# High and low part of x in one 512-column matmul for the products P2, P7 and P3 too

## What was changed

For every batch but the first, P2, P7 and P3 become paired as well (the last batch's P2 stays as it was). Their 16 high-weight matmuls of 256 columns become 8 of 512. For P2 and P3 ScalarE seeds the left half with the kept sum and the right half with zeros, later copies the right half into y, and VectorE adds the left half to it. For P7 ScalarE copies the right half into `nu`, VectorE adds the left half there, and the two subtractions read `nu` instead of the bank.

```diff
 def paired(g):
 
-    return UNIT[g][0] > 0 and UNIT[g][2] in ("P1", "P6", "P5", "P4")
+    return UNIT[g][0] > 0 and not (UNIT[g][0] == LAST and UNIT[g][2] == "P2")
...
+        def c_seeded(g):
+
+            b, j, kind = UNIT[g]
+            return y_of(b, j)[:, 0 if kind == "P2" else 2, :]
...
             def copy_right(g):
 
                 act.wait_ge(unit_done, g + 3)
-                copy(home(g), right_bank(g)).then_inc(right_copied, 1)
+                if kind_of(g) in SEEDED:
+                    copy(seeded_home(g), right_bank(g)).then_inc(right_copied, 1)
+                elif kind_of(g) == "P7":
+                    if UNIT[g][1] > 0:
+                        act.wait_ge(evicted, EVICTED[place(UNIT[g][0], UNIT[g][1] - 1, "P7")])
+                    copy(nu[:, :], right_bank(g)).then_inc(right_copied, 1)
+                else:
+                    copy(home(g), right_bank(g)).then_inc(right_copied, 1)
...
                 bank_released(g)
-                copy(bank(g), (q11 if kind == "P2" else q12)[:, at(j)]).then_inc(seeded, 1)
-
-            def evict_seeded(g):
+                kept_sum = (q11 if kind == "P2" else q12)[:, at(j)]
+                if paired(g):
+                    act.wait_ge(zero_ready, 1)
+                    copy(right_bank(g), zero[:, :].to_broadcast([P, HALF_TOK]))
+                copy(bank(g), kept_sum).then_inc(seeded, 1)
...
-                    if kind_of(g - 1) in SEEDED:
+                    if kind_of(g - 1) in SEEDED and not paired(g - 1):
                         evict_seeded(g - 1)
...
                 dve.wait_ge(unit_done, g + 3)
                 if kind == "P7":
+                    product_ = bank(g)
+                    if b > 0:
+                        dve.wait_ge(right_copied, RIGHT_NO[g])
+                        add(nu[:, :], bank(g), nu[:, :]).then_inc(evicted, 1)
+                        dve.wait_ge(evicted, FREED[g])
+                        product_ = nu[:, :]
                     y_home(b, b > 0, j)
-                    sub(c_tile(b, j, 3), bank(g), q12[:, at(j)]).then_inc(evicted, 1)
-                    sub(c_tile(b, j, 1), q21[:, at(j)], bank(g)).then_inc(evicted, 1)
+                    sub(c_tile(b, j, 3), product_, q12[:, at(j)]).then_inc(evicted, 1)
+                    sub(c_tile(b, j, 1), q21[:, at(j)], product_).then_inc(evicted, 1)
+                elif kind in SEEDED:
+                    dve.wait_ge(right_copied, RIGHT_NO[g])
+                    add(c_seeded(g), bank(g), c_seeded(g)).then_inc(seed_evicted, 1)
...
-                    if kind_of(g - 1) == "P7" or (UNIT[g - 1][0] == 0 and kind_of(g - 1) in ("P6", "P4")):
+                    if UNIT[g - 1][0] == 0 and kind_of(g - 1) in ("P6", "P4", "P7"):
                         evict(g - 1)
```

More of the change, by code:

```diff
@@ L129 @@
 HOME_OF = {"P1": 0, "P4": 1, "P5": 2}
-EVICTED, SEED_NO, RIGHT_NO, P1_NO, NU_NO = {}, {}, {}, {}, {}
+EVICTED, FREED, SEED_NO, RIGHT_NO, P1_NO, NU_NO = {}, {}, {}, {}, {}, {}
 counted = 0
@@ L139 @@
     elif kind == "P7":
-        EVICTED[g] = counted + 2
-        counted += 2
+        FREED[g], EVICTED[g] = counted + (1 if b > 0 else 2), counted + (3 if b > 0 else 2)
+        counted = EVICTED[g]
     if kind in SEEDED:
@@ L145 @@
         P1_NO[g] = len(P1_NO) + 1
-    if paired(g) and kind in HOME_OF:
+    if paired(g) and kind != "P6":
         RIGHT_NO[g] = len(RIGHT_NO) + 1
@@ L283, in low_rank_chain @@
         eye = sb("eye", P, f32)
+        zero = sb("zero", 1, f32)
         tb = [ps(f"tb{i}") for i in range(4)]
@@ L296, in low_rank_chain @@
         tail_stored = sem("tail_stored")
-        ones_ready, eye_ready = sem("ones_ready"), sem("eye_ready")
+        ones_ready, eye_ready, zero_ready = sem("ones_ready"), sem("eye_ready"), sem("zero_ready")
         warm_ready = sem("warm_ready")
@@ L579, in bank_released @@
                     elif held in EVICTED:
-                        act.wait_ge(evicted, EVICTED[held])
+                        act.wait_ge(evicted, FREED.get(held, EVICTED[held]))
                     else:
@@ L613, in seed, with seeded_home @@
                 bank_released(g)
-                copy(bank(g), (q11 if kind == "P2" else q12)[:, at(j)]).then_inc(seeded, 1)
-            def evict_seeded(g):
+                kept_sum = (q11 if kind == "P2" else q12)[:, at(j)]
[3 more added lines that the diff above has]
+                copy(bank(g), kept_sum).then_inc(seeded, 1)
+            def seeded_home(g):
                 b, j, kind = UNIT[g]
-                act.wait_ge(unit_done, g + 3)
                 if kind == "P2" and b < LAST and j >= 2:
@@ L626, in evict_seeded @@
                     act.wait_ge(evicted, EVICTED[place(b, j, "P7")])
-                n = 0 if kind == "P2" else 2
-                copy(y_of(b, j)[:, n, :], bank(g)).then_inc(seed_evicted, 1)
+                return c_seeded(g)
+            def evict_seeded(g):
+                act.wait_ge(unit_done, g + 3)
+                if UNIT[g][0] == LAST:
+                    act.wait_ge(seed_evicted, SEED_NO[g] - 1)
+                copy(seeded_home(g), bank(g)).then_inc(seed_evicted, 1)
             def split_form(f, piece, raw):
@@ L823, in add_out @@
                                     accum_op=ADD).then_inc(added[j % 2], 16)
+            nc.gpsimd.memset(zero[:, :], 0.0).then_inc(zero_ready, 1)
             nc.gpsimd.memset(eye[:, :], 1.0).then_inc(ones_ready, 1)
@@ L1158, in bank_free @@
                     elif held in EVICTED:
-                        pe.wait_ge(evicted, EVICTED[held])
+                        pe.wait_ge(evicted, FREED.get(held, EVICTED[held]))
                     else:
```

## The computation

```python
# x: (8, 512, 2048) f32, weight: (8, 2048, 2048), A: (8, 2048, 16), B: (8, 16, 2048), ids: (8,)
x = x + einsum('bsi,boi->bso', x, weight[ids])
x = x + einsum('bnr,bor->bno', einsum('bni,bri->bnr', x, B[ids]), A[ids])   # scaling is 1.0
```

## Where the time went without the edit

| | before |
|---|---|
| median of 3 runs | 1399.19 us |
| the profiled execution, its own time | 1399.41 us |
| its span in the trace | 1397.8 us |
| PE busy | 1375.2 us (98%), 9411 matmuls |
| weight loads busy | 1279.4 us (92%) |
| VectorE (DVE) busy | 1266.8 us (91%), 1586 instructions |
| ScalarE (ACT) busy | 917.3 us (66%), 1359 instructions |
| granted TensorE clock | 9 (0.9 or more) in all 40 slices |

### Its profile

How to read it: one execution, slowest core, us unless ns; L and a number is a source line. 1 busy time by engine, 2 the same in 40 slices (tenths; PEclk the granted TensorE clock), 3 DMA queues, 4 the chain that set the end, 5 groups by cost and what they waited for, 6 DMA issues and landing times.

```text
span 1397.8 us, 26493 instructions
## 1 busy us (share of the span) xinstructions
PE 1375.2 (98%) x9411; PEld 1279.4 (92%) x9411; DVE 1266.8 (91%) x1586; ACT 917.3 (66%) x1359; POOL 89.5 (6%) x106
## 2 busy tenths in 40 slices
PE   8899999999999999999999999999999999999997
PEld 7899998899988998889988899889998899988997
DVE  6999999989998999989999889998999989999875
ACT  5346667676667666767667766676667676666653
POOL 0000001100011000110001100010001100011000
PEclk9999999999999999999999999999999999999999
DMA  6777879998799987999869998799878998789843
GB/s 271 271 239 235 284 233 271 287 290 279 249 266 302 281 284 228 295 276 304 266 212 309 287 299 273 203 319 270 294 259 237 296 287 281 255 252 290 250 148 121
DMA packets 111811, 368.74 MB, mean 264 GB/s; under 512 B 12096, under 2 KB 25408, under 8 KB 111680
## 3 DMA queue, kind: packets, MB, share of 16 engines
q1 hardware_dynamic: 97280, 314.61, 64.0%
q0 software_dynamic: 14112, 51.39, 20.6%
q10 hardware_dynamic: 288, 1.05, 0.2%
HBM read 304.09 MB, written 62.91 MB: 263 GB/s over the span
## 4 chain that ended last, share of the span: by engine, by line
PE 91%; DVE 4%; issue 2%; DMA 1%; SPq 1%; ACT 0%; POOL 0%; POOLq 0%; DVEq 0%; ACTq 0%
PE tb L1175 29%; PE tb L1188 29%; PE tb L1183 27%; PE bx L1118 4%; PE ta L1131 2%; DVE w_raw L855 1%; DMA kept<-xT 1%; DVE w_lo L858 1%; DVE kept L855 1%; DVE form L858 1%; PE bx_second L1201 0%; SPq L412 0%; DVE kept L858 0%; SPq L423 0%; DVE x_first L858 0%
## 5 line engine op out<-in xcount | busy, mean ns | idle before, releaser
L554 ACT ACTIVATE w_hi<-w_raw 128x1024 fp32r<-128x1024 f32 x448 | 474.9, 1060 | 381.5 <-PE tb L1183 180.9
L858 DVE TENSOR_TENSOR w_lo<-w_raw,w_hi 128x1024 fp32r<-128x1024 f32 x448 | 546.3, 1221 | 91.0 <-ACT w_hi L554 88.5
L1188 PE MATMUL tb<-form,w_lo 128*128 128x256 f32 x3584 | 502.3, 283 | 7.5 <-DVE w_lo L858 7.4
L1188 PEld LDWEIGHTS tb<-form,w_lo 128*128 128x128 f32 x3584 | 475.5, 191 | 26.8 <-DVE w_lo L858 9.4
L1183 PE MATMUL tb<-form,w_hi 128*128 128x256 f32 x3581 | 469.7, 284 | 3.0 <-ACT w_hi L554 2.8
L1183 PEld LDWEIGHTS tb<-form,w_hi 128*128 128x128 f32 x3581 | 450.6, 193 | 9.3 <-issue 2.5
L1175 PE MATMUL tb<-form,w_hi 128*128 128x512 f32 x1792 | 447.5, 392 | 0.0
L1175 PEld LDWEIGHTS tb<-form,w_hi 128*128 128x128 f32 x1792 | 326.7, 189 | 62.8
L855 DVE TENSOR_TENSOR w_raw<-w_raw 128x1024 f32<-128x1024 f32 x214 | 260.7, 1218 | 0.0
L858 DVE TENSOR_TENSOR form<-kept,form 128x1024 fp32r<-128x1024 f32 (+2 forms) x82 | 91.2, 1115 | 3.4 <-ACT form L554 3.2
L837 POOL DMA_DIRECT2D w_raw<-wT x42 | 38.7, 921 | 843.5 <-DVE w_lo L858 841.1
(11 more groups left out here) (52 smaller groups left out, 607.9 us busy)
## 6 DMA issues: line engine op xcount, KB each, us to landing
w_raw<-wT SPq DMA_DIRECT2D x406, 512.0 KB, 5.7
kept<-xT SPq DMA_DIRECT2D x66, 512.0 KB, 6.5
outT<-y SPq DMA_DIRECT2D x56, 512.0 KB, 6.5
outT<-y POOLq DMA_DIRECT2D x56, 512.0 KB, 7.8
x_first<-xT SPq DMA_DIRECT2D x46, 512.0 KB, 6.4
w_raw<-wT POOLq DMA_DIRECT2D x42, 512.0 KB, 8.5
a_raw<-aT SPq DMA_DIRECT2D x56, 128.0 KB, 6.8
outT<-kept SPq DMA_DIRECT2D x16, 256.0 KB, 2.6
```

Of the source, the lines that this page charges most:

```text
L554: return nc.scalar.activation(out, in_, COPY)
L858: return nc.vector.tensor_tensor(out, a, b, SUB)
L1188: last = nc.tensor.matmul(bank(g), w_lo[g % 2][:, k * P:(k + 1) * P], form[f][:, at(2 * k)], start=False, stop=k == KT - 1, skip_group_che ...
```

## Expected

VectorE was taken to become the bound in a row's last 24 units. From 1399.19 us, some 8 us lost over six middle rows and about 2 us won in the last gave likeliest 1405 us, range 1388 to 1417.

## Measured

Change in run time: +1.6%.

The changed kernel took 1421.24 us (median of 5 runs, 1418.32 to 1422.77) beside 1399.19 us before: a ratio of 1.0157, with a 95% interval of 1.0146 to 1.0167. The prediction was 1405 us with a range to 1417: the direction was right, the time lies above the range, and the forecast loss of 6 us is less than a third of the 22 us that came.

A forecast was written before the change was run, and what follows sets the result against it.

The forecast's parts named there:

- TensorE's gain: High-weight matmuls of 160 units: 0.10 to 0.14 us a unit saved, 16 to 22 us over the kernel.
- VectorE's new work: Last 24 units of a row: one more 256-column add per unit at 0.33 us, 8 us a row.
- The bound that was named: Last 24 units: VectorE becomes the bound, 77 + 8 = 85 us of work where TensorE could take about 81.
- what VectorE's new work costs a row: Six middle rows: 1 to 2 us lost in each, some 8 us in all.
- The lead of one unit: Last 24 units: low weights can come some 3 us late before TensorE stalls, hiding part of the 4 us overshoot.
- the lag is not worked off at once: Next row's first units: they keep VectorE nearly full, so its lateness lasts into them; no separate size given.
- The last row: Last row, where no next x is prepared: about 2 us won.
- ScalarE: Last 24 units: about 9 us more a row on 58 of 84 us, which fits.

## Looking back

### Why the direction was right and the size wrong

**The main cause.** The change makes VectorE the bound of the last 24 units of a row. Its list there already filled 77 of 84 us; the change puts 24 adds and 8 waits for its own result on top, and what it takes off TensorE no longer counts. In all VectorE gets 160 more adds of 256 columns, 0.33 us each. With these adds cut to 8 columns and all else as changed the kernel took 1391.3 us, against 1421.2 us with them whole: 30 us hang on 40.5 us of VectorE's time. The adds alone, put into the kernel before, took it from 1399.1 to 1410.1 us, and with VectorE waiting for its own result after the 56 adds in P7's place, as the change has it, to 1415.4 us.

**TensorE's gain.** Forecast: 0.10 to 0.14 us a unit, 2.4 to 3.4 us in a row's 24. It was 0.08 us a unit (1.92 to 1.84 us for the high-weight block), 1.9 us a row, and 160 x 0.08 = 13 us in all instead of 16 to 22. The group's averages and the window counts both put it too high; the start-to-start times of one unit, in the same trace, have it exactly. And none of it reached the time: with seven of every eight wide matmuls split again the changed kernel took 1418.7 us, no more than with them whole. Where VectorE has room, the gain does arrive: 1391.3 us with the adds cut to 8 columns is 7.8 us under the kernel before, though VectorE still has 13 us more to do there.

**VectorE's new work.** The forecast of 8 us a row (24 adds at 0.33 us) holds: its busy time in a row went from 156.4 to 164.4 us. It left out the wait for VectorE's own result: P7's sum in `nu` is read by the next instruction, which starts 0.45 us after the add instead of 0.33. That is 1 us a row in the list, and it cost 5.3 us in the kernel with the adds alone.
The Trainium skill, "VectorE: DVE Perf Modes", section "The DRAIN you can't avoid", reports eight tensor copies in a chain that took 13.88 us with a semaphore after each and with one after the last alone, and says that the semaphore costs nothing extra there. The trace of this kernel does not agree, with 0.45 us against 0.33 and the 5.3 us measured, and the measurement decides.

**The bound that was named.** VectorE, with 77 + 8 us of work in 84: right. In the changed kernel it runs from 634.3 to 708 us with one gap of 0.27 us, and TensorE, never idle there before, has 3.4 us idle in 84.

**The step that failed: what VectorE's new work costs a row.** The forecast counted the 24 adds and nothing beside them, let a lead of one unit hide a part, and came to 1 to 2 us lost in a row, some 8 us in the six. A middle row became 3.4 us longer, 169.7 to 173.0 us. The adds by themselves, in the kernel before, made it 1.7 us longer (171.4 us), which is inside the forecast, though 10 us in six rows and not 8. What the forecast put at nothing, without a reason, is the wait for VectorE's own result that comes with the add in P7's place: with it a row took 172.3 us, and it cost 5.3 us of the kernel's time, almost as much as the whole loss that was forecast (6 us). The rest of the miss is the last row, where 2 us were not won, and some 6 us that no run isolates, told below.

**The lead of one unit.** It puts the first stall off and takes none away later. At 634.3 us, where the stretch begins, VectorE has caught up: it waits 2.28 us for high weights. The first stall for low weights comes at 654.9 us, some 20 us later, and from there on what VectorE cannot do in time is paid on whichever wait comes first, in each row anew. The kernel before had little to give there: VectorE already ran with no gap from 676 to 700 us. That the lag is not worked off at once was forecast and is so: one stall (0.47 us at 724 us) falls into the next row's first units. In the row from 632 to 745 us five of the six stalls are waits of 0.2 to 0.6 us for low weights or a bank, and one is 2 us for the bank that P7 and the next batch's P1 share. Taking P7 out earlier cut that one to 0.5 us, and the kernel still took 1419.5 us.

**The last row.** Forecast: about 2 us won, since no next x is prepared. Only 0.3 us were won. The stretch from the sixth middle row's rank-16 start to the last row's grew from 161.7 to 165.2 us, much as a middle row did, and what follows to the end went from 76.8 to 76.5 us.

**ScalarE.** Forecast: 9 us more a row, which fits. It was 7.5 us (116.9 to 124.4 us busy in a row), and it fits: with the copies of zeros left out the changed kernel took 1421.0 us, the same. A few tenths of a microsecond in a row may still hang on them.

**What stays open.** From 1415.4 us (the kernel before with the adds and the wait for VectorE's own result) to 1418.7 us (the whole change with the matmuls split) some 3 us are not isolated. The waits for ScalarE's copies of the right halves and its copies of zeros are candidates. Two others look weak: an add that reads a bank is no longer in VectorE's list than one that does not (0.33 to 0.35 us and 0.34), and with P7 taken out early the rows are as long.
The last 2.5 us, to 1421.2 us, lie within overlapping intervals, and they go with TensorE's clock. In the profiled execution of the changed kernel the granted clock fell to 0.50 behind the 2 us stall in two of six middle rows, which makes them 173.3 and 173.6 us long; the three full rows without a fall average 172.8 us, and with the matmuls split, where it never fell behind that stall, a row is 172.7 us. The changed kernel's five executions had mean granted clocks of 0.991 to 0.995, and the one at 0.995 is the shortest (1418.3 us); with the matmuls split the clocks were 0.996 to 0.998. So the wide matmuls themselves seem to cost nothing, and the longer stall that comes with them (1.97 us against 1.57) costs a little more by way of the clock. That is argued from these rows; no run changed the clock alone.

### What to carry to other kernels

Before work is moved from TensorE to another engine, add up that engine's list over the stretch where it lands, with start-to-start times and the waits on its own results. If the sum passes what the stretch takes, count the overshoot each time round, and do not set the gain of the relieved engine against it; a lead of one unit puts the first stall off and does not cover a lasting excess. And when one long stall stands out on an engine that is waiting for a full one, moving it forward only renames it: look for work to take off the full engine.

### What the runs showed of the hardware

- An instruction of VectorE that must wait for the one right ahead of it starts 0.11 to 0.12 us later than one that need not (0.45 us after a 256-column add instead of 0.33 to 0.34). On a full engine 56 such waits cost 5.3 us of the kernel's time.
- An add of 8 columns still takes 0.07 to 0.08 us of VectorE's list, a 256-column one 0.33, a 1024-column one 1.13 to 1.14. The Trainium skill, "Vector Engine (DVE) Microarchitecture Reference", section "Measured stream behaviour on trn2", gives 1.04 ns a column and about 75 ns for each instruction; the trace agrees, as an estimate by it is 0.08, 0.34 and 1.14 us.
- In this f32r stream a 512-column matmul follows the last at 0.23 us, and two of 256 columns with the same weights at 0.24 us, although each of the two has a weight load of its own: 16 in 1.92 us against 8 in 1.84. With weight loads busy for 81.58 of 84 us before the change, halving those of the high part bought 0.08 us in a unit of 2.88.
- A stall of TensorE can cost more than its length. Behind a stall of 1.96 to 1.98 us the granted clock fell to 0.50 for about 3.4 us in two of six middle rows of the changed kernel, and in four of six with the copies of zeros left out; behind one of 1.56 to 1.58 us (matmuls split) or 0.50 us (P7 taken out early) it fell in none of six. A row with such a fall was some 0.7 us longer in the changed kernel (173.3 and 173.6 us, against 172.8 on average in the others).
